# Turning the keys before the array sees them: gated slot attention on one core, keys projected feature-first and turned back over DRAM

## The chip, the cores and the metric

One core of a Trainium2 chip. The metric is device time in microseconds (us) of one launch: the median of three runs is 1430.35 us (1430.33 to 1430.42).

## The reference, cut to what matters

Input: 4 batches of 512 tokens, width 512. Sixteen heads with keys and values of 128 and 64 slots each. An attention over slots is followed by a layer norm, a 512 x 512 linear layer and a second layer norm (both with the residual). All in float32.

```
q, k   = rope(hs @ Wq.T), rope(hs @ Wk.T)          # per head, 128 features
v, g   = hs @ Wv.T, hs @ Wg.T
s      = clip(hs @ Ws1.T @ Ws2.T + bs2, -32, 32)   # 64 slots per head
z      = cumlogsumexp(s over tokens); es = exp(s); enz = exp(-z)
A      = where(causal, q @ k.T * scale, 0)
ok     = enz * (A @ es);  qv = softmax(ok over slots)
W2     = where(causal, (qv * enz) @ es.T, 0)
o      = W2 @ v
o_g    = rmsnorm(o) * g_norm_weight * silu(g)
x      = layernorm(hs + o_g @ Wo.T)
out    = layernorm(x + x @ (weight * scale).T + bias)
```

## The kernel before

**Tiling.** Heads go in 4 groups of 4, tokens in 16 chunks of 128, four chunks to a batch. A step does one chunk of one group; there are 64 steps, group by group, batch by batch, chunk c = 0 to 3 in a batch. Within a chunk the scores are a 128 x 128 block per head; what came before in the batch is carried in a state (es.T @ k and es.T @ v, `bank_c`, 64 slots x 256 columns per head), so the last chunk of a batch (c = 3) makes no state. Every projection is three products of rounded high and low halves (hi x hi, hi x lo, lo x hi) over four blocks of 128 input features. The step of chunk i works on chunk i and prepares the next: it projects V, the gate G and (before) K of chunk i + 1, and Q two chunks ahead. Every engine has its own hand-written order with semaphores; nothing reorders it. i is the step, n = i + 1.

**Q is projected turned, K is not.** `project_q` (L1055) keeps the weights in the array and streams two chunks (256 tokens) past them, for two of the four heads a step: features on partitions, tokens along the row, 24 matmuls of 256 columns. `project` (L1069) for K, V and G keeps the tokens in the array and streams 512 output columns: 12 matmuls of 512. So q comes out as the scores want it (features on partitions). K comes out with tokens on partitions, as the states want it; `rotate` (L752) applies rope on VectorE, `k_sum` (L486, GpSimd) adds the two halves into `kv`, TensorE turns the four heads (`transposes`, L1075, into `bank_a` or `bank_t`), and ScalarE copies them to `kT`.

**The order on TensorE in a step** (L1189): Q of chunk i + 2; ok.T products (L1221, L1225); K; two transposes of okT (L1245); the slot scores s (L1254); V; then in chunks 0 to 2: G, transposes of prob (L1271), of k (L1077), of es (L1087), W2 products (L1292, L1296), states (L1330), o (L1316), a state transpose (L1338), scores of the next chunk (L1103), output projection of chunk i - 1 (`project_out`, L1274, into `bank_t`). In chunk 3: prob, output projection into `bank_a`, W2, es, G, k, o, scores.

**VectorE** in a step (L927): add the output projection to its row (`add_part`), turn the 32 x 32 blocks of the normalised o (`turn_blocks`, L836), rope of q, scale okT, max and shift, rope of k, clip s, sums, the low half of oT (`low_oT`, L970), scale pT (L968), gate, mask of W2 (L843), running sums of es and their reciprocal (`make_enz`, L812), o times gate, sum of squares, variance, mask of the scores (`mask_a`).

**ScalarE** (L645): exp of prob; exp of s (`exp_s`); the high half of oT, copied from `oT_raw` once `oT_in` says that it has landed; V; tanh of G; copies of kT, es, the states; squares of o.

**The turn of o over DRAM.** VectorE's transpose turns 32 x 32 blocks only. `turn_o` (L400) on SyncE's queue (SP) puts the blocks in place: four DMAs of 64 KB write `o_blocks` to `o_scratch`, a wait for all of them, and one DMA of 256 KB reads it back as `oT_raw`. SP issues in the order of its program: hs of a later chunk, weights, the finished row of chunk i - 2 (`store_part`), `turn_o(i - 1)`, the next row to add to.

```
sp.dma_start(to[a], o_blocks[32 * a:32 * a + 32, :]...).then_inc(o_blocks_out, 16)   # four of these
sp.wait_ge(o_blocks_out, 64 * j)
sp.dma_start(oT_raw[:, :], o_dram).then_inc(oT_in, 16)
```

At a change of group the last batch loads the next weights, 1 MB each, into two raw buffers, and splits them into halves. In the last batch of the last group the second phase (layer norms and linear layer) is interleaved.

Of the kernel before, what the change touches and what calls it, by code (L numbers as in the profile page):

```python
# [21 lines left out]
P = 128  # L22
# [3 lines left out]
HG = 4  # L26
# [20 lines left out]
for name, width in (("cos", CB * 64), ("sin", CB * 128), ("cos_q", T), ("sin_q", T), ("keep", P), ("identity", P), ("gnorm", 1), ("one", 1), ("u_own", 1), ("u_hi", 1), ("w_own", 1), ("w_hi", 1),  # L47
                    ("ws2", HEADS * M)):
    start = sum(stop - first for first, stop in SMALL.values())
    SMALL[name] = (start, start + width)  # L50
# [4 lines left out]
def gated_slot_attention_block(nc, hs_cols, hs_rows, w_groups, ws1, small_in, ffn_w, ffn_scale, ffn_bias, out):  # L55
    with ExitStack() as ctx:
# [13 lines left out]
        o_dram = nc.dram_tensor("o_scratch", (P, F), F32, kind="Internal").ap()  # L70
# [9 lines left out]
        small = sb("small_ops", SMALL_COLS)  # L80
        cos_t, sin_t, cos_q, sin_q, keep, ident, gn, one_row, u_of_own, u_of_hi, w_of_own, w_of_hi, ws2_raw = [small[:, a:b] for a, b in SMALL.values()]
# [10 lines left out]
        masked, o_sq, kT = [sb(n, F)[:, :] for n in ("masked", "o_sq", "kT")]  # L92
# [9 lines left out]
        qT = [sb(f"qT{s}", HG * 2 * P) for s in range(2)]  # L102
        rope_a, rope_b = sb("rope_a", F), sb("rope_b", F)
        esT = sb("esT", H)
# [8 lines left out]
        o_blocks, oT_raw = sb("o_blocks", F), sb("oT_raw", F)  # L113
# [44 lines left out]
        def quarters(t):  # L158
# [4 lines left out]
            (qT[0][:, 0:D], kv[0][:, 0:D], kv[1][:, 0:D], qT[0][:, D:2 * D]), (kT, kv[0][:, D:2 * D], kv[1][:, D:2 * D], o_sq), (gate[0], gate[1], masked, rope_a))]  # L163
# [4 lines left out]
        for name in ("first", "second"):  # L168
# [18 lines left out]
        w_hi_made, w_lo_made, wk_lo_made, wo_hi_made, wo_lo_made = [  # L187
            sem(n) for n in ("w_hi_made", "w_lo_made", "wk_lo_made", "wo_hi_made", "wo_lo_made")]
# [3 lines left out]
        kT_mm, pT_mm, ok_mm, oT_mm, s1_mm = [sem(n) for n in ("kT_mm", "pT_mm", "ok_mm", "oT_mm", "s1_mm")]  # L192
        s1_made, k_states_made = sem("s1_made"), sem("k_states_made")
        q_turned, q_summed, k_turned, k_summed = [sem(n) for n in ("q_turned", "q_summed", "k_turned", "k_summed")]
        kT_made, v_made, states_made, a_masked, w2_masked = [
            sem(n) for n in ("kT_made", "v_made", "states_made", "a_masked", "w2_masked")]
        th_made, gate_made, s_clipped, es_made, esT_made, cumsT_made = [
            sem(n) for n in ("th_made", "gate_made", "s_clipped", "es_made", "esT_made", "cumsT_made")]
        o_blocks_made, o_blocks_out, oT_in = [sem(n) for n in ("o_blocks_made", "o_blocks_out", "oT_in")]
        ok_scaled, ok_maxed, ok_shifted, prob_made, prob_summed, pT_made = [  # L200
# [22 lines left out]
        def out_is_late(c):  # L223

            return c < CB - 1
# [7 lines left out]
        def kT_bank(c):  # L233
            return bank_a if out_is_late(c) else bank_t
# [27 lines left out]
        def next_raw_in(m, g):  # L262

            return g * 3 + (2 if m == WK else 3) if SLOT[m] == 0 else g * 2 + (1 if m == WQ else 2)
# [5 lines left out]
                     [o_sq, o_gated[:, :], states[:, :], gate[1]]]  # L270
# [38 lines left out]
        def turned_blocks(t):  # L309
            return t[:, :].rearrange("p (a h x) -> p h a x", h=HG, x=32)  # L310
# [28 lines left out]

        def kv_of(slot, which):  # L340
            return kv[slot].rearrange("p (h e x) -> p h e x", e=2, x=P)[:, :, which, :]
# [7 lines left out]
        def _(sp):  # L349
# [22 lines left out]
            sp.dma_start(small[:, 0:TABLE_COLS], small_in[:, 0:TABLE_COLS]).then_inc(const_in, 16)  # L372
# [3 lines left out]
            sp.dma_start(small[:, TABLE_COLS:], small_in[:, TABLE_COLS:]).then_inc(ws2_in, 16)  # L376
# [7 lines left out]
            sp.wait_ge(k_mm, 1)  # L384
# [14 lines left out]

            def turn_o(j):  # L400
                sp.wait_ge(o_blocks_made, j)
                to = o_dram.rearrange("(b r) (a x) -> a r b x", r=32, x=P)
                for a in range(4):
                    sp.dma_start(to[a], o_blocks[32 * a:32 * a + 32, :].rearrange("r (b x) -> r b x", x=P)
                                 ).then_inc(o_blocks_out, 16)
# [3 lines left out]
            def step(u, g, b, c, last, left):  # L409
# [22 lines left out]
                if c and i > 2:  # L432
                    store_part(i - 2)
# [1023 lines left out]
```

## Time and profile before

| | before |
|---|---|
| median of three runs | 1430.35 us |
| the profiled execution's own time | 1429.93 us |
| its span, first to last instruction | 1428.1 us |
| busy: PE / DVE / POOL / ACT | 96% / 72% / 31% / 30% |
| mean granted TensorE clock | 0.998 |
| DMA, mean over the span | 82 GB/s |

PE is TensorE, PEld its weight loads, DVE VectorE, ACT ScalarE, POOL GpSimd, SP SyncE's DMA queue. Matmuls overlap, so the time that a run of them takes is read from start to start, not from the sum of their durations.

### The profile page before, as it was taken

The numbers are of one execution on the slowest core, as the hardware profiler recorded it, in microseconds if no ns is written. First come the engines' busy times: TensorE is split into PE (matmuls) and PEld (weight loads), VectorE is DVE, ScalarE is ACT, GpSimd is POOL, SyncE is SP. The second block draws the span as 40 slices with busy tenths as digits, with TensorE's granted clock in tenths as the row PEclk, the third lists the DMA queues.
The fourth block names the chain that finished last, engine by engine and source line by source line (L and its number), as shares of the span: only waits on it lengthen the run. The fifth ranks groups of instructions, "written<-read, shape, count | busy, mean of one in ns | idle before, by whom it ended". The sixth has DMA issues, their size and how long they took to land.

```text
span 1428.1 us, 22753 instructions
## 1 busy us (share of the span) xinstructions
PE 1370.6 (96%) x8944; PEld 1134.3 (79%) x8944; DVE 1027.7 (72%) x1808; ACT 428.4 (30%) x857; POOL 443.6 (31%) x376
## 2 busy tenths in 40 slices
PE   7899999999999999999999999999999999999988
PEld 5788888788787878878778887887787788888766
DVE  6877776677876767667876766667777666767777
ACT  5322322233222322223332222223323222322346
POOL 2222232233332322223433222323432322232245
PEclk9999999999999999999999999999999999999999
DMA  6121221233221122123322212222321221222233
GB/s 247 31 67 57 62 75 55 91 101 111 89 75 53 61 74 74 52 89 134 106 65 67 74 53 67 75 78 93 126 91 58 75 68 52 67 67 84 87 126 118
DMA packets 83192, 117.47 MB, mean 82 GB/s; under 512 B 9232, under 2 KB 41616, under 8 KB 80784
## 3 DMA queue, kind: packets, MB, share of 16 engines
q1 hardware_dynamic: 80496, 111.32, 24.4%
q10 hardware_dynamic: 2592, 4.72, 0.9%
q8 instruction: 71, 1.16, 0.3%
q14 instruction: 33, 0.27, 0.1%
HBM read 78.52 MB, written 37.49 MB: 81 GB/s over the span
## 4 chain that ended last, share of the span: by engine, by line
PE 76%; DVE 16%; issue 3%; POOL 3%; DMA 1%; ACT 1%; SPq 0%; POOLq 0%; ACTq 0%; DVEq 0%
PE bank_kg L1045 21%; PE bank_t L1045 9%; PE bank_qv L1045 8%; PE bank_wo L1316 4%; PE bank_a L1045 4%; PE bank_qv L1062 3%; PE bank_qv L1065 3%; PE bank_qv L1064 3%; PE bank_c L1330 3%; PE bank_a L1103 3%; PE bank_wo L1292 3%; PE bank_wo L1221 2%; DVE rope_b L774 2%; DVE oT L732 2%; DVE w_lo L732 1%
## 5 line engine op out<-in xcount | busy, mean ns | idle before, releaser
L513 POOL TENSOR_TENSOR rms<-var,minus_half 128x4 f32<-128x4 f32 x64 | 65.1, 1018 | 511.4 <-DVE var L1016 511.4
L1045 PE MATMUL bank_kg<-w_hi,hs_hi 128*128 128x512 f32 x504 | 207.3, 411 | 2.2 <-DVE w_lo L732 2.2
L1045 PE MATMUL bank_kg<-w_hi,hs_lo 128*128 128x512 f32 x504 | 199.1, 395 | 0.0
L1045 PE MATMUL bank_kg<-w_lo,hs_hi 128*128 128x512 f32 x504 | 198.8, 394 | 0.0
L672 ACT ACTIVATE prob<-prob 128x256 f32<-128x256 f32 x64 | 26.7, 418 | 536.6 <-DVE prob L953 536.6
L483 POOL TENSOR_TENSOR qT<-rope_a,rope_b 128x512 f32<-128x512 f32 x64 | 82.6, 1291 | 247.8 <-DVE rope_b L774 247.8
L1062 PE MATMUL bank_qv<-hs_hi,w_hi 128*128 128x256 f32 x496 | 140.4, 283 | 0.7 <-issue 0.7
L1065 PE MATMUL bank_qv<-hs_hi,w_lo 128*128 128x256 f32 x496 | 138.5, 279 | 0.0
L1064 PE MATMUL bank_qv<-hs_lo,w_hi 128*128 128x256 f32 x496 | 138.5, 279 | 0.0
L1045 PE MATMUL bank_t<-wo_hi,oT 128*128 128x512 f32 x376 | 128.6, 403 | 0.0
L488 POOL TENSOR_TENSOR kv<-rope_a,rope_b 128x512 f32<-128x512 f32 x64 | 82.5, 1289 | 137.8 <-DVE rope_b L762 137.8
L1045 PEld LDWEIGHTS bank_kg<-w_hi,hs_hi 128*128 128x128 f32 x504 | 94.4, 187 | 32.5 <-issue 13.4
L823 DVE RECIPROCAL enzT<-cumsT 128x256 f32<-128x256 f32 x64 | 112.2, 1753 | 2.2
L1045 PEld LDWEIGHTS bank_kg<-w_hi,hs_lo 128*128 128x128 f32 x504 | 94.7, 188 | 23.2
L477 POOL TENSOR_TENSOR hs_lo<-hs_raw,hs_hi 128x512 fp32r<-128x512 f32 x63 | 96.6, 1533 | 43.6 <-ACT hs_hi L551 43.6
L1045 PEld LDWEIGHTS bank_kg<-w_lo,hs_hi 128*128 128x128 f32 x504 | 94.7, 188 | 19.3
L1045 PE MATMUL bank_qv<-w_hi,hs_hi 128*128 128x512 f32 x252 | 100.1, 397 | 4.5 <-DVE w_lo L732 4.5
L1045 PE MATMUL bank_qv<-w_hi,hs_lo 128*128 128x512 f32 x252 | 100.0, 397 | 0.0
L1045 PE MATMUL bank_qv<-w_lo,hs_hi 128*128 128x512 f32 x252 | 99.9, 396 | 0.0
L1062 PEld LDWEIGHTS bank_qv<-hs_hi,w_hi 128*128 128x128 f32 x496 | 93.2, 188 | 2.7 <-issue 0.9
L1064 PEld LDWEIGHTS bank_qv<-hs_lo,w_hi 128*128 128x128 f32 x496 | 92.9, 187 | 1.8
L1065 PEld LDWEIGHTS bank_qv<-hs_hi,w_lo 128*128 128x128 f32 x496 | 93.3, 188 | 0.0
(212 smaller groups left out, 3008.8 us busy)
## 6 DMA issues: line engine op xcount, KB each, us to landing
w_raw<-w_groups SPq DMA_DIRECT2D x16, 1024.0 KB, 5.3
x_scratch<-part SPq DMA_DIRECT2D x64, 256.0 KB, 2.0
hs_raw<-hs_cols SPq DMA_DIRECT2D x63, 256.0 KB, 3.2
o_scratch<-o_blocks SPq DMA_DIRECT2D x252, 64.0 KB, 1.8
oT_raw<-o_scratch SPq DMA_DIRECT2D x63, 256.0 KB, 2.7
part<-x_scratch SPq DMA_DIRECT2D x48, 256.0 KB, 3.0
part<-hs_rows SPq DMA_DIRECT2D x16, 256.0 KB, 3.0
w_raw<-x_scratch SPq DMA_DIRECT2D x16, 256.0 KB, 3.0
```

Source lines behind the costliest of these rows:

```text
L477: pool.tensor_tensor(in_pair(hs_lo, j), tiles_of(hs_raw[(j - 1) % 2][:, :]), in_pair(hs_hi, j).bitcast(F32), ALU.subtract).then_inc(hs_lo_ ...
L483: pool.tensor_tensor(qT[pair % 2][:, F * half:F * half + F], rope_a[:, :], rope_b[:, :], ALU.add).then_inc(q_summed, 1)
L488: pool.tensor_tensor(kv_of(slot, 0), per_head(rope_a[:, :]), per_head(rope_b[:, :]), ALU.add).then_inc(k_summed, 1)
L513: pool.tensor_tensor(rms[:, :], var[:, :], minus_half[:, :], ALU.pow).then_inc(rms_made, 1)
L732: return dve.tensor_tensor(dst, src, hi.bitcast(F32), ALU.subtract)
L823: dve.reciprocal(enzT[:, :], cumsT[slot][:, :])
L1045: mm = pe.matmul(dst, x, y, start=start and n == 0, stop=stop and n == 2, **kw)
L1062: pe.matmul(out_cols, w_hi[WQ][:, w_cols], hi, start=k == 0 and x == 0, stop=False, skip_group_check=True)
L1064: pe.matmul(out_cols, w_hi[WQ][:, w_cols], lo, start=False, stop=False, skip_group_check=True)
L1065: mm = pe.matmul(out_cols, w_lo[WQ][:, w_cols], hi, start=False, stop=k == KT - 1, skip_group_check=True)
L1103: mm = pe.matmul(bank_a[:, P * h:P * h + P], kT[:, P * h:P * h + P], qT_of(n, h), start=True, stop=True)
L1316: mm = pe.matmul(o_of(h), masked[:, head], kv[now][:, 2 * P * h + P:2 * P * h + 2 * P], start=False, stop=True, skip_group_check=True)
```

## The change

1. K is projected like Q (`project_turned`): two chunks ahead, two heads a step, weights in the array, 24 matmuls of 256 columns. Rope works on features by partitions (`rotate`, as for q before), `k_sum` writes `kT` directly, now two buffers of two chunks. The four transposes on TensorE and the copy of kT on ScalarE go; the two old tables of rope go.
2. The states need k with tokens on partitions. In chunks 0 to 2 VectorE turns the 32 x 32 blocks of kT (`turn_k_blocks`) and SP puts them in place over a second scratch (`turn_k`): four writes, a wait, one read into `kv`. It stands in SP's queue ahead of `turn_o`. K and V lie in `kv` by blocks of 32 columns now.
3. On TensorE, G comes straight after V in every chunk. Chunks 0 to 2: prob, es, states, W2, scores, state transpose, o, output projection. Chunk 3: prob, es, output projection (into `bank_c`), W2, scores, o.
4. On ScalarE `exp_s` comes behind the copy of oT; es.T has two buffers. On VectorE rope of k comes before the max of ok; the mask of the scores and the reciprocal come before o times gate; in chunk 0 `turn_blocks` comes behind the scaling of okT. ok.T products wait for `o_gated_made` of the step before.
5. The next group's weights: K is loaded in chunk 0 with Q, G and V in chunk 2, ahead of that step's turns in SP's queue; GpSimd makes the low half of G.

```diff
@@ SP
+            def turn_k(n, slot):
+                sp.wait_ge(k_blocks_made, n)
+                for a in range(4):
+                    sp.dma_start(by_block(k_dram, a), rows_of_block(k_blocks, a)).then_inc(k_blocks_out, 16)
+                sp.wait_ge(k_blocks_out, 64 * n)
+                sp.dma_start(kv[slot][:, 0:F], k_dram).then_inc(k_in, 16)
...
                 if c == 0 and last:
                     load_w(WQ, g + 1)
-                if c == 3 and last:
+                    load_w(WK, g + 1)
+                if c == 2 and last:
                     sp.wait_ge(wk_lo_made, g + 1)
                     load_w(WG, g + 1)
-                if c and i > 2:
+                    w_split(g * 4 + 1, g * 2 + 1)
+                    load_w(WV, g + 1)
+                if i > 2:
                     store_part(i - 2)
+                if has_state(c):
+                    turn_k(carried(u, c), c % 2)
                 if i > 1:
                     turn_o(i - 1)
@@ GpSimd
+            def k_sum(n):
+                pair, half = half_of(n)
                 pool.wait_ge(k_turned, n)
+                pool.tensor_tensor(kT[pair % 2][:, F * half:F * half + F], rope_a[:, :], rope_b[:, :], ALU.add
+                                   ).then_inc(k_summed, 1)
...
+                if i + 2 <= STEPS:
+                    k_sum(i + 2)
@@ ScalarE
+                if last and c == 1:
+                    act.wait_ge(k_mm, i + 2)
+                    w_split(WK, next_raw_in(WK, g))
                 if not left:
                     tick(2, 2)
-                if left:
-                    exp_s((c + 1) % 2, n)
                 if i > 1:
...
                     from_bank(per_block(oT_hi), turned_blocks(oT_raw), oT_in, 16 * (i - 1), oT_hi_made)
                 if left:
-                    from_bank(kv_of((c + 1) % 2, 1), per_head(bank_qv[:, :]), v_mm, n, v_made)
+                    exp_s((c + 1) % 2, n)
+                    from_bank(all_v((c + 1) % 2), per_block(bank_qv[:, :]), v_mm, n, v_made)
@@ VectorE
+            def turn_k_blocks(j, n):
+                dve.wait_ge(k_summed, 2 * ((j - 1) // 2) + 2)
+                if n > 1:
+                    dve.wait_ge(k_blocks_out, 64 * (n - 1))
+                dve.transpose(blocks_first(k_blocks[:, :]),
+                              of_chunk(kT, j).rearrange("p h (b x) -> p h b x", x=32)).then_inc(k_blocks_made, 1)
...
-                if c and i > 2:
-                    add_part(i - 2, bank_t)
-                if i > 1:
-                    turn_blocks(i - 1)
+                if i > 2:
+                    add_part(i - 2, bank_t if c else bank_c)
+                if has_state(c):
+                    turn_k_blocks(i, carried(u, c))
                 if last and c == 3:
                     w_split_half(WV, g * 4 + 3, 0)
+                if i > 1 and c:
+                    turn_blocks(i - 1)
                 if i + 2 <= STEPS:
-                    dve.wait_ge(k_summed, i)
-                    rotate_q(i + 2, bank_qv)
+                    rotate_q(i + 2, bank_qv, k_summed, i + 1)
...
                 dve.scalar_tensor_tensor(okT, okT_acc, SCALE, enzT[:, :], ALU.mult, ALU.mult).then_inc(ok_scaled, 1)
+                if i > 1 and not c:
+                    turn_blocks(i - 1)
...
+                if i + 2 <= STEPS:
+                    rotate_k(i + 2, bank_kg, q_summed, i + 2)
                 dve.wait_ge(ok_mm, i)
...
+                if left:
                     make_gate((c + 1) % 2, n)
+                    sum_es((c + 1) % 2, n, c == CB - 1)
...
+                mask_w2(i)
+                if left:
+                    mask_a(n)
+                    invert_sums((c + 1) % 2, n)
...
                 dve.wait_ge(o_squared, i)
                 dve.tensor_tensor(by_parity(o_gated[:, :]), paired(1), by_parity(gate[c % 2]), ALU.mult
                                   ).then_inc(o_gated_made, 1)
@@ TensorE
+            first_turned(WQ, (bank_qv, bank_a), q_mm)
+            first_turned(WK, (bank_kg, bank_c), k_mm)
...
+                if i > 1:
+                    pe.wait_ge(o_gated_made, i - 1)
...
+                    project_turned(WK, i + 2, bank_kg).then_inc(k_mm, 1)
...
+                if left:
+                    pe.wait_ge(esT_made, i)
+                    turn_es(nxt, n)
+                if has_state(c):
+                    pe.wait_ge(k_in, 16 * carried(u, c))
                     for h in range(HG):
...
+                else:
+                    project_out(bank_c)
...
+                if has_state(c):
+                    scores(n)
                     pe.wait_ge(k_states_made, carried(u, c))
...
+                elif left:
                     scores(n)
...
+                if has_state(c):
                     project_out(bank_t)
```

## Rows read from the trace of the kernel before

**Rows 1.** The page, busy time and share of the span of each engine.

```profile
PE 1370.6 (96%) x8944; PEld 1134.3 (79%) x8944; DVE 1027.7 (72%) x1808; ACT 428.4 (30%) x857; POOL 443.6 (31%) x376
```

**Rows 2.** Waits of PE: engine, line, what for, us in total, times, longest.

```profile
PE bank_a L1045 <- DVE oT L732: 19.5, 16, 3.0
PE bank_wo L1292 <- DVE pT L968: 10.2, 10, 1.4
...
PE bank_qv L1045 <- DVE w_lo L732: 4.5, 3, 1.5
PE bank_wo L1245 <- DVE okT L943: 4.2, 16, 0.3
```

**Rows 3.** Chain of waits, 524 to 562 us: start, duration, what.

```profile
549.78 2.80 PE bank_kg L1045 x12
...
552.81 0.44 PE bank_a L1077 x4
...
556.43 0.89 PE bank_a L1103 x8
```

**Rows 4.** Timeline of PE, 518 to 553 us: start, duration, what [idle before].

```profile
518.67 0.28 PE L1062 MATMUL bank_qv<-hs_hi,w_hi 128*128 128x256 f32 x1
...
521.59 0.66 PE L1221 MATMUL bank_wo<-masked,es 128*64 128x128 f32 x8
...
542.54 0.66 PE L1221 MATMUL bank_wo<-masked,es 128*64 128x128 f32 x8
...
546.43 0.44 PE L1245 MATMUL bank_wo<-small_ops,okT 128*128 128x128 f32 x2 [0.24 <-DVE okT L943]
...
552.42 0.38 PE L1271 MATMUL bank_t<-small_ops,prob 128*128 128x128 f32 x2
```

**Rows 5.** Timeline of DVE around the change of batch, 534 to 546 us.

```profile
534.30 0.69 DVE L845 TENSOR_TENSOR masked<-bank_wo,small_ops 128x512 f32<-128x512 f32 x1 [0.41 <-PE bank_wo L1296]
...
535.91 1.75 DVE L823 RECIPROCAL enzT<-cumsT 128x256 f32<-128x256 f32 x1
...
539.43 0.69 DVE L1011 TENSOR_TENSOR o_gated<-bank_wo,gate 128x512 f32<-128x512 f32 x1 [0.64 <-ACT o_sq L703]
...
540.75 0.16 DVE L1016 SCALAR_TENSOR_TENSOR var<-sum_sq,eps_sum 128x4 f32<-128x4 f32 x1
...
543.22 0.71 DVE L841 STREAM_TRANSPOSE o_blocks<-o_gated 128x512 f32<-128x512 f32 x1 [1.71 <-POOL o_gated L515]
543.86 0.65 DVE L771 TENSOR_TENSOR rope_a<-bank_qv,small_ops 128x512 f32<-128x512 f32 x1
...
545.95 0.42 DVE L943 SCALAR_TENSOR_TENSOR okT<-bank_wo,enzT 128x256 f32<-128x256 f32 x1
```

**Rows 6.** Timeline of SP's queue, 290 to 550 us.

```profile
331.02 1.77 SPq L404 DMA_DIRECT2D o_scratch<-o_blocks  x4
335.40 0.34 SPq L407 DMA_DIRECT2D oT_raw<-o_scratch  x1
...
543.96 1.77 SPq L404 DMA_DIRECT2D o_scratch<-o_blocks  x4
547.06 0.34 SPq L407 DMA_DIRECT2D oT_raw<-o_scratch  x1
```

**Rows 7.** Timeline of ACT, 549 to 550 us.

```profile
549.41 0.42 ACT L583 ACTIVATE es<-s_clip 128x256 f32<-128x256 f32 x1 [1.17 <-DVE s_clip L804]
549.76 0.63 ACT L551 ACTIVATE oT<-oT_raw 128x512 fp32r<-128x512 f32 x1
```

**Rows 8.** The operations on tile pT: who waited for it (us, times).

```profile
  PEld bank_wo L1292: 19.0, 48
```

**Rows 9.** DMA issues: count, KB each, median us to landing.

```profile
w_raw<-w_groups SPq DMA_DIRECT2D x16, 1024.0 KB, 5.3
```

**Rows 10.** Timeline of PE at the start, 15 to 19 us.

```profile
15.16 0.61 PE L1145 MATMUL bank_a<-hs_raw,w_raw 128*128 128x128 f32 x4
15.60 3.60 PE L1131 MATMUL bank_kg<-w_raw,part 128*128 128x512 f32 x8
```

More of the change, by code:

```diff
@@ L1036, in _ @@
             tick(5, 1)
[L1037 removed]
+            add_part(STEPS, bank_a)
             last_phase(dve, 4, tick, begin=6, before=2 * LAST)
@@ L1072, in project @@
                                  cols((w_hi[m], w_lo[m]), F * k, F), start=k == 0, stop=k == KT - 1)
-                return mm
-            def transposes(src, dst, apart=P):
-                for h in range(HG):
-                    mm = pe.transpose(dst[:, P * h:P * h + P], src[:, apart * h:apart * h + P], ident)
                 return mm
@@ L1265, in step, with project_out @@
                     project(WV, bank_qv, n).then_inc(v_mm, 1)
[L1266 to L1274 removed]
+                def project_out(dst):
                     if c == 1 and b == 0:
@@ L1306, in project_gate @@
                     project(WG, bank_kg, n).then_inc(g_mm, 1)
-                def turn_k():
-                    pe.wait_ge(k_summed, n)
-                    transposes(kv[nxt], kT_bank(c), apart=2 * P).then_inc(kT_mm, 1)
-                def o_products():
-                    pe.wait_ge(w2_masked, i)
-                    for h in range(HG):
-                        head = slice(P * h, P * h + P)
-                        mm = pe.matmul(o_of(h), masked[:, head], kv[now][:, 2 * P * h + P:2 * P * h + 2 * P], start=False, stop=True,
-                                       skip_group_check=True)
-                    mm.then_inc(o_mm, 1)
@@ L1320, in step @@
-                if out_is_late(c):
-                    project_gate()
-                    turn_prob()
-                    turn_k()
+                pe.wait_ge(prob_made, i)
+                if i > 2:
+                    pe.wait_ge(part_made, i - 2)
+                for r in range(2):
+                    mm = pe.transpose(bank_t[:, P * r:P * r + P], prob[:, P * r:P * r + P], ident)
+                mm.then_inc(pT_mm, 1)
+                if left:
                     pe.wait_ge(esT_made, i)
@@ L1332, in step @@
                                        start=c == 0 and h < 2, stop=True, skip_group_check=True)
                     mm.then_inc(states_mm, 1)
-                    o_products()
+                else:
+                    project_out(bank_c)
+                pe.wait_ge(pT_made, i)
+                pe.wait_ge(esT_made, i)
+                if left:
+                    pe.wait_ge(s_clipped, n)
+                for h in range(HG):
+                    rows, at = slice(64 * (h % 2), 64 * (h % 2) + 64), slice(P * (h // 2), P * (h // 2) + P)
+                    mm = pe.matmul(w2_of(h), esT[now][rows, at], pT[rows, at], start=True, stop=True)
@@ L1335, in step @@
+                if c:
+                    for h in range(HG):
+                        rows, at = slice(64 * (h % 2), 64 * (h % 2) + 64), slice(P * (h // 2), P * (h // 2) + P)
+                        mm = pe.matmul(o_of(h), pT[rows, at], s2_of(h), start=False, stop=False,
+                                       skip_group_check=True)
+                mm.then_inc(w2_mm, 1)
+                if has_state(c):
+                    scores(n)
                     pe.wait_ge(k_states_made, carried(u, c))
```

423 lines of the change are left out of this document (176 added, 247 removed).

## The prediction

> **What bounds the kernel now.** I read the page first: TensorE is busy for 96% of the span and VectorE for 72% [rows 1], so the array's work and the holes in it make the time. The waits of TensorE come next [rows 2]. The reader is to see that they are few: 19.5 us for the low half of oT, 16 times; 10.2 us for pT; 4.5 us for V's low weights, 3 times; 4.2 us for okT, 16 times. Then the chain of waits [rows 3] gives the price of a run of matmuls from end to end: 2.80 us for a projection of twelve, 0.44 us for the four transposes of k, 0.89 us for eight score matmuls (as many as o has). What the change can win is the transposes and those holes. What it can lose is decided by whether its new work on VectorE and on SP's queue ends before the array asks for it.
>
> **The change part by part.**
>
> *K turned.* Twelve matmuls of 512 columns take 2.80 us [rows 3]. Q is projected today in the new form; from its first matmul to the ok products it takes 21.59 - 18.67 = 2.92 us, the small gap at the end included [rows 4]. So K costs the same to 0.1 us: taken as nothing.
>
> A page speaks against this. The Trainium skill, "TensorE: Matmul & The Clock Gate", section "Back-to-back issue gap", holds that spacing is set by the weight load and the stream together and gives 131 ns sustained at 512 columns and 81 ns at 128. By it, with an estimate of 98 ns at 256 on the line between, K would go from 1.57 to 2.35 us a step, 48 us in 62 steps. The trace disagrees: 2.80 / 12 = 233 ns and 2.92 / 24 = 122 ns a matmul.
>
> *The transposes of k* leave TensorE: 64 x 0.44 = **-28.2**. The copy of kT leaves ScalarE, which is busy for 30% [rows 1]; nothing.
>
> *Chunk 3.* G's 2.80 us now stand between V and the output projection, so the low half of oT is there in time. Of the 19.5 us, the longest wait (3.0) is in the last step and one of the others is behind the loop; the other 14, at 16.5 / 15 = 1.1 each, go: **-15.4**. What is late next there is W2's mask, below.
>
> *V's low weights at a change of group.* The load comes a chunk sooner; VectorE's first half of the split still stands in front of rope. I take 1.2 of each 1.5: **-3.6**; bounds 0 and -4.5.
>
> *pT.* The 10.2 us belong to steps in which VectorE splits weights or the second phase runs; that work still stands ahead of pT. Nothing, with bounds -5 and +5.
>
> *W2 to o.* In chunk 3 the scores (0.89) stand between them. VectorE's mask takes 0.69 [rows 5], about 0.9 with its semaphores: just covered. In chunks 0 to 2 the state transpose comes on top.
>
> *The new chain into chunk 0.* Here I follow VectorE, SP and ScalarE in order, from the moment at which the mask of chunk 3's W2 begins (time 0); all durations from the same place of the old trace, where the order was shorter. The mask of the scores can start at 0.95, when they are out, and takes 0.65; the reciprocal takes 1.75, to 3.35; from o times gate to the variance is 40.75 - 39.43 = 1.32, and 0.16 to its end: 4.8. `add_part`, an operation of the mask's size, ends at 5.5. Now the new transpose of k's blocks: from the start of such a transpose to SP's first write is 43.96 - 43.22 = 0.74 [rows 5, 6], so 6.2. From first write to the issue of the read back is 47.06 - 43.96 = 3.10 [rows 6]: 9.3. SP holds `turn_o` until then; after the 0.34 of that issue its own four writes start at 9.7 and the read at 12.8. From that issue to ScalarE's copy of oT is 49.76 - 47.06 = 2.70 [rows 6, 7]: 15.5. The copy takes 0.63 and `exp_s`, which now stands behind it, 0.42 [rows 7]: es at **16.5**. Before, `exp_s` did not wait for oT.
>
> The array in the same time: o needs the mask (0.9) and 0.89 more, so q starts at 1.8 and the ok products at 4.7 [rows 4]. From these to the okT transposes is 46.43 - 42.54 = 3.89, of which 0.24 is a wait: 8.35. VectorE reaches okT after the transpose (0.64), rope of q and okT (45.95 - 43.86 = 2.09, then 0.42): 8.7, so the array waits 0.35 instead of 0.26: 15 x 0.1 = **+1.4**. From there to the transposes of prob is 52.42 - 46.43 = 5.99 [rows 4], to those of es 0.22 more (half of 0.44): **14.9**. es is 1.6 us late. Three of the fifteen such steps have the low-rank pair in front (8 matmuls at 0.12, 0.94 us), and wait 0.66. 12 x 1.6 + 3 x 0.66 = **+21.2**. Behind es on ScalarE stand V's copy, tanh and the copy of es.T, and for these VectorE waits ahead of W2's mask: o late as well, between nothing and a mask's 0.69; I take 0.3: **+4.5**.
>
> *The same chain in chunks 1 and 2.* From the start of q: `add_part` done at 0.9, write 1.6, read 4.7, writes of o 5.1, read 8.2, copy 10.9, es 12.0. The array asks at 2.92 + 3.65 + 0.45 (the second half of the ok products, like half the scores) + 5.99 + 0.22 = 13.2. Hidden, with 1.2 us to spare; if that cover goes, 31 steps pay. In chunk 3 no k is turned. k itself is read back at about 7.4 (chunk 0: 12.0 on its own clock) and wanted by the states after es: hidden.
>
> *W2 behind the states.* Weight loads wait 19.0 us for pT, 48 times [rows 8], of which the array feels only the end; now the states stand in between. Bounds 0 and -19; I take 0.08 each, the most that fits between two starts: **-4**.
>
> *Weights in chunk 2.* G and V, 1 MB at 5.3 us each [rows 9], stand ahead of the writes of k on SP's queue, three times. Bounds: nothing, if they are through when the writes come; 10.6 - 1.2 = 9.4 each, if all of it lies ahead. They are issued when the splits of chunk 1 are done, some 2 us before the step, so most is over; 1 each: **+3**.
>
> *VectorE's rope of k* is 0.6 us longer and the new transpose 0.7, on 14.4 + 1.3 of some 20 us a step; the max of ok comes 2 us later, and prob is still ready ahead of V's and G's end. Nothing.
>
> *Start and end.* Chunk 2's keys are projected at the start: four runs of 0.44 a block, four blocks, 7.1 us where K took 3.53 [rows 10]: +3.6. The loop has one K less: -2.8. Step 63 has neither q nor K over its turns: 1.2 - 2.92 - 2.8 = 4.5 us short. Together **+5**.
>
> Sum: -28.2 - 15.4 - 3.6 - 4 + 1.4 + 21.2 + 4.5 + 3 + 5 = -16.1. From the profiled execution's 1429.93 (span 1428.1 and 1.8 around it): 1413.8; the median of the runs lies 0.4 above it: **1414**.
>
> **The rivals.**
>
> *A, the forecast: faster, and half of the gain given back in chunk 0.* 1414, between 1400 and 1427.
>
> *B: chunk 0 waits for nothing.* If oT lands 1.6 us sooner than I reckon (transfers of k and o that overlap better, a VectorE ahead of me), 27.1 of the loss goes: 1387. Against it: the 3.10 us are mostly issue (1.77) and landing of the last write; neither shrinks.
>
> *C: the round trip is longer, and chunks 1 and 2 wait too. Slower.* One place, SP's two turns in series; o's writes now run while k is read. The old trace has a turn with 35.40 - 31.02 = 4.38 instead of 3.10 [rows 6]. Each x us more costs 15x + 31 (x - 1.2). At x = 1.2 that is 18 us and the gain is gone; with 1.28, one such write in every step, 21.7: 1436. For it: two more 256 KB trips a step. Against it: DMA has much room, and the slow turn is rare.
>
> *D: no change.* The gain of 51 us met by as much waiting, between A and C: 1427 to 1433.
>
> *E: the twelve more weight loads show.* K turned loads weights 24 times instead of 12. A load is busy for 1134.3 / 8944 = 0.127 us [rows 1]; were the additional ones all exposed, that is 1.5 us in each of 62 steps, 94 us: 1508. Against it: Q has the same shapes and operands, and its 24 loads are covered [rows 4]. The Trainium skill's rule above ("TensorE: Matmul & The Clock Gate", "Back-to-back issue gap") is of this kind; by its figures the loss is an estimated 48 us.
>
> **How the numbers follow.** A 0.5, B 0.2, C 0.21, D 0.08, E 0.01. No change means within 0.2%, 2.9 us, about what a measurement of this kernel can tell: 1427.5 to 1433.2. A and B are faster but for a sliver of A: 0.68. Same: D and that sliver, 0.1. Slower: C and E, 0.22. The range from 1387 (B) to 1438 (C with one slow write a step) leaves 1 in 10 on either side. A's own range is 1400 to 1427.
>
> **What would show it.** In the profile after: no transposes of k; K's rows like Q's; the wait for oT's low half gone from chunk 3's output projection. In chunk 0 of each batch, the transposes of es (or their weight load) waiting some 1.6 us for es, whose exp stands right behind a copy of oT that waits for its DMA; in chunks 1 and 2 no such wait. SP's o writes should start about 0.4 us after the read of k, some 3.5 us after k's first write. The prediction is wrong if those es waits are absent (B), if they stand in chunks 1 and 2 (C), or if o waits for W2's mask by more than a few tenths in every step.

## The result: slower by 3.7%

The changed kernel takes 1483.61 us, the median of four runs (1480.85 to 1486.28), against 1430.34 us of the kernel before, run beside it. The ratio is 1.0372, 95% interval 1.0353 to 1.0392. Forecast were 1414 us and a range that ended at 1438; the time lies outside it, and on the other side.

The profiled execution took 1484.26 us, its span is 1482.5. First the page of the kernel after, busy time of each engine, then the clock of its core (us of the span, mean granted TensorE clock):

```profile
PE 1376.1 (93%) x9476; PEld 1171.6 (79%) x9476; DVE 1066.6 (72%) x1853; ACT 386.1 (26%) x793; POOL 458.1 (31%) x379
```

```profile
core 0: 1482.5 us, clock 0.976
```

TensorE's share has fallen from 96% [rows 1] to 93%. Its idle time is 1482.5 - 1376.1 = 106.4 us, against 1428.1 - 1370.6 = 57.5 before: 48.9 more. And although the transposes of k, 28.2 us by the forecast, are gone, it is busy for 5.5 us longer. The second row says why: at a mean granted clock of 0.976, the clock holds back (1 - 0.976) x 1482.5 = 35.6 us, against (1 - 0.998) x 1428.1 = 2.9 before. So the 54.4 us by which the span grew are 48.9 us more of holes (idle time of TensorE between its first and last instruction) and some 33 us of clock, less some 28 us of gain. The clock is printed to a thousandth, so each such loss is good to 0.7 us. Nothing in the prediction speaks of the clock.

The waits of TensorE in the kernel after:

```profile
PE bank_e L1081 <- ACT es L607: 44.7, 28, 3.1
PE bank_wo L1313 <- DVE pT L1002: 14.0, 10, 1.5
PE bank_wo L1335 <- DVE w_and_sq L859: 9.9, 4, 3.8
...
PE bank_wo L1243 <- DVE okT L959: 4.6, 3, 2.2
PE bank_c L1043 <- DVE oT L744: 4.4, 1, 4.4
PE bank_e L1325 <- ACT states L575: 3.1, 3, 1.4
...
PE bank_a L1043 <- DVE oT L744: 1.4, 1, 1.4
```

The wait for oT, 19.5 us [rows 2], is down to 4.4 + 1.4: 13.7 us less, where 15.4 were forecast. In its place stand 44.7 us for es, where 21.2 were forecast. By the timeline, 15 of the 28 are in chunk 0 of a batch, from 1.5 to 3.1 us each, 35.3 together; 13 more, 9.4 us, are in chunks 1 and 2. The wait for W2's mask (`w_and_sq`) is new: 9.9 us, nearly all in three places.

**One chunk 0, step by step.** VectorE's mask of W2 in the chunk before and its turn of o's blocks, then SP's queue, ScalarE and TensorE in the kernel after (start, duration):

```profile
468.08 0.69 DVE L859 TENSOR_TENSOR w_and_sq<-bank_wo,small_ops 128x512 f32<-128x512 f32 x1 [2.34 <-PE bank_wo L1317]
...
476.42 0.70 DVE L855 STREAM_TRANSPOSE o_turning<-o_gated 128x512 f32<-128x512 f32 x1
```

```profile
474.10 1.81 SPq L425 DMA_DIRECT2D k_scratch<-k_blocks  x4
477.22 0.34 SPq L427 DMA_DIRECT2D kv<-k_scratch  x1
477.61 1.87 SPq L418 DMA_DIRECT2D o_scratch<-o_turning  x4
481.27 0.34 SPq L420 DMA_DIRECT2D o_turning<-o_scratch  x1
```

```profile
483.94 0.63 ACT L575 ACTIVATE oT<-o_turning 128x512 fp32r<-128x512 f32 x1 [2.97 <-DMA o_turning<-o_scratch]
484.48 0.40 ACT L607 ACTIVATE es<-s_clip 128x256 f32<-128x256 f32 x1
```

```profile
482.57 0.38 PE L1291 MATMUL bank_t<-small_ops,prob 128*128 128x128 f32 x2
485.02 0.41 PE L1081 MATMUL bank_e<-small_ops,es 128*128 128x128 f32 x2 [2.07 <-ACT es L607]
```

Measured from the start of the mask, with the forecast in brackets: k's first write 6.0 (6.2), k's read 9.1 (9.3), o's first write 9.5 (9.7), o's read 13.2 (12.8), oT's copy 15.9 (15.5), es 16.8 (16.5), the array ready for it at 14.7 (14.9). The order of events is the forecast one to 0.4 us. o's turn, from first write to read, takes 3.66 us, where [rows 6] have 3.10. Over the kernel after, the median of that turn is 3.63 us in the 46 steps in which k's read is issued just ahead of it, and 3.13 in the 17 others; before it was 3.11 in 63.

**The clock.** Busy time of each engine in three stretches of 4 us of the kernel after, around another chunk 0, where the array waited 3.10 us for es up to 1177.19 (columns: stretch, length, PE, PEld, DVE, ACT, POOL busy, granted clock, DMA share, GB/s):

```profile
1170.00:1174.00 4.00, 4.00 (x19) 2.97 (x17) 2.49 (x7) 0.42 (x1) 1.30 (x1) 1.00 0.42 107
1174.00:1178.00 4.00, 0.90 (x5) 0.51 (x6) 1.03 (x2) 1.89 (x5) 0.00 (x0) 0.90 0.61 197
1178.00:1182.00 4.00, 4.00 (x27) 2.71 (x26) 2.20 (x5) 1.06 (x4) 0.00 (x0) 0.67 0.00 0
```

The array is busy at the full clock, then idle for most of 4 us, and the granted clock falls to its lower level, 1.2 of 2.4 GHz, for part of the last stretch, while the array is busy again. The eight matmuls of the states, 1.08 us elsewhere in this kernel, took 1.98 there. Such a fall costs 1.7 us, or twice that where it lasts twice as long (four of them). There are 16 before the end of the span, and seven stand at a chunk 0's wait for es, the others at waits for the mask, pT, okT or oT, or in the start. Each begins in such a wait or at most 1.4 us behind it. Not every hole has one: the wait of 2.95 us that ended at 567.73 has none behind it.

### The profile page after: what moved, and what is told of

It reads as the page before. It is cut to its first block, busy times and chain, and to the rows that moved or that the text cites. A ratio compares the mean times of both kernels' runs of the same rounds, so it can differ in the third digit from the quotient of the medians.

```text
span 1482.5 us, 24100 instructions
## 1 busy us (share of the span) xinstructions
PE 1376.1 (93%) x9476; PEld 1171.6 (79%) x9476; DVE 1066.6 (72%) x1853; ACT 386.1 (26%) x793; POOL 458.1 (31%) x379
## 4 chain that ended last, share of the span: by engine, by line
PE 58%; DMA 16%; DVE 11%; SPq 7%; issue 4%; ACT 3%; POOL 1%; POOLq 0%; DVEq 0%; ACTq 0%
PE bank_t L1043 9%; PE bank_kg L1043 6%; PE bank_qv L1043 6%; DMA o_turning<-o_scratch 6%; DMA o_scratch<-o_turning 5%; PE bank_a L1097 5%; DMA k_scratch<-k_blocks 4%; PE bank_wo L1335 3%; SPq L418 3%; SPq L425 3%; PE bank_c L1043 3%; PE bank_wo L1313 3%; PE bank_c L1300 3%; PE bank_kg L1061 2%; PE bank_qv L1061 2%
## 5 line engine op out<-in xcount | busy, mean ns | idle before, releaser
L1061 PE MATMUL bank_kg<-hs_hi,w_hi 128*128 128x256 f32 x496 | 145.6, 294 | 0.0
L1064 PE MATMUL bank_kg<-hs_hi,w_lo 128*128 128x256 f32 x496 | 138.6, 279 | 0.0
L1063 PE MATMUL bank_kg<-hs_lo,w_hi 128*128 128x256 f32 x496 | 138.5, 279 | 0.0
L504 POOL TENSOR_TENSOR kT<-rope_a,rope_b 128x512 f32<-128x512 f32 x64 | 83.3, 1302 | 136.5 <-DVE rope_b L772 136.5
L744 DVE TENSOR_TENSOR oT<-o_turning,oT 128x512 fp32r<-128x512 f32 x63 | 43.5, 690 | 103.6 <-ACT oT L575 103.6
L1043 PE MATMUL bank_kg<-w_hi,hs_hi 128*128 128x512 f32 x252 | 100.0, 397 | 2.7 <-DVE w_lo L744 2.7
L1061 PEld LDWEIGHTS bank_kg<-hs_hi,w_hi 128*128 128x128 f32 x496 | 93.0, 188 | 10.6 <-issue 10.6
L1043 PE MATMUL bank_kg<-w_hi,hs_lo 128*128 128x512 f32 x252 | 99.8, 396 | 0.0
L1043 PE MATMUL bank_kg<-w_lo,hs_hi 128*128 128x512 f32 x252 | 99.6, 395 | 0.0
```

The lines of the kernel that those rows point to most:

```text
L504: pool.tensor_tensor(kT[pair % 2][:, F * half:F * half + F], rope_a[:, :], rope_b[:, :], ALU.add).then_inc(k_summed, 1)
L1043: mm = pe.matmul(dst, x, y, start=start and n == 0, stop=stop and n == 2, **kw)
L1061: pe.matmul(out_cols, w_hi[m][:, w_cols], hi, start=k == 0 and x == 0, stop=False, skip_group_check=True)
L1063: pe.matmul(out_cols, w_hi[m][:, w_cols], lo, start=False, stop=False, skip_group_check=True)
L1064: mm = pe.matmul(out_cols, w_lo[m][:, w_cols], hi, start=False, stop=k == KT - 1, skip_group_check=True)
```

## The experiments

Each ratio is to the kernel before, run beside on the same chip (medians 1430.9 to 1432.7 us). "Clock" is (1 - mean granted clock) x span of the profiled execution, as above: 35.6 us for the kernel after, 31.1 to 38.6 over its four runs.

**e1_exp_first: the place of the exp.** `exp_s` back ahead of oT's copy.

```diff
+                if left:
+                    exp_s((c + 1) % 2, n)
                 if i > 1:
...
-                if left:
-                    exp_s((c + 1) % 2, n)
```

> The next chunk's exp of s_clip stands ahead of the copy of the turned o on ScalarE again, as in the kernel before; all else as in the kernel after. Theory 'the whole chain is late' (o's turn returns late, and both the exp and, on VectorE, the low half of oT stand ahead of what the array asks for): the waits for es (44.7 us, 28 times) go, but in chunk 0 the low half of oT still stands ahead of pT on VectorE, so W2 waits there for pT some 2 us and chunk 0 gains 0.7 us at most; the waits in chunks 1 to 3 (0.3 to 1.3 us each, 13 times) go. 1468 to 1480 us, and the waits for pT rise from 14 to 35 us or more. Rival 'the place of the exp alone': the es waits go and nothing takes their place, 1483.6 - 44.7 - up to 30 of the low clock that followed them, 1405 to 1440 us.

1467.59 us, ratio 1.0269 (1.0237 to 1.0301). The waits for es are gone; the first row of the waits of e1_exp_first is

```profile
PE bank_wo L1314 <- DVE pT L1003: 46.1, 28, 4.7
```

The wait went one operand further: 44.7 us for es became 32 more for pT, which VectorE makes behind oT's low half. Clock 35.2. The whole chain is late, not the exp alone; the time is 0.4 us under what that theory gave.

**e2_oT_behind: take o's turn off what the array asks for.** exp first; in chunks 0 to 2 oT's high copy behind the states' copies, its low half behind W2's mask.

```diff
@@ ScalarE
...
                     copy(state_of(states, 1), state_of(bank_c, 1)).then_inc(states_made, 1)
+                    high_oT()
@@ VectorE
...
                 mask_w2(i)
+                if has_state(c):
+                    low_oT()
```

> In chunks 0 to 2 the exp stands first, the high copy of the turned o behind the copies of the states on ScalarE, and its low half behind the masked W2 on VectorE: nothing that the array asks for before W2 stands behind o's turn any more; o's turn and k's turn on SP stay as they are. Theory 'es and pT are late because of o's turn, and the holes pull TensorE's clock down': the waits for es (44.7 us) go without new ones for pT, and of the 34.6 us that the granted clock takes (sum of one minus the granted clock over the span) at least half goes: 1405 to 1430 us. Rival 'the clock falls for another reason': 1435 to 1445 us, with the loss to the clock still near 30 us. Rival 'the output projection, now waiting for oT, takes the hole over': a wait for oT of 1 to 3 us in each chunk 0, 1445 to 1475 us.

1414.84 us, ratio 0.9898 (0.9866 to 0.9929): 69 us less than the kernel after, and 1% faster than the kernel before. No wait for es, 0.3 us for pT; clock (1 - 0.988) x 1411.3 = 16.9 (in its slowest run 29.8). 44.7 + 13.7 + 18.7 = 77 us went, and a wait for oT came, in three places that e8_low_behind_mask looks at:

```profile
PE bank_t L1055 <- DVE oT L750: 9.6, 3, 3.2
```

The first theory holds.

**e3_filled: is it the idling that costs clock?** Products that nobody reads, in the hole.

```diff
+                if c == 0 and i > 1:
+                    for x in range(16):
+                        pe.matmul(bank_c[:, 0:2 * P], w_hi[WG][:, 0:P], hs_hi[0][:, 0:2 * P], start=True, stop=True,
+                                  skip_group_check=True)
                 if left:
                     pe.wait_ge(esT_made, i)
                     turn_es(nxt, n)
```

> The kernel after, with 16 more products of 256 columns (0.118 us each by the kernel's own of this shape, 1.9 us) ahead of the transposes of es in each chunk 0 but the first; their result is used by nothing. They fill the hole and take no time from it where it is 2 us or longer. Theory 'the clock falls because the array stood idle': the seven falls that follow a hole of chunk 0 (1.7 or 3.4 us each, some 15 us) go, those of the other chunks stay, and the time falls by 10 to 16 us to 1467 to 1474 us although work is added. Rival 'the clock falls for another reason': the loss to the clock stays near 34.6 us and the time is 1483 to 1487 us.

1472.54 us, ratio 1.0285 (1.0266 to 1.0305): 11.1 us less than the kernel after, with 240 more matmuls. Clock (1 - 0.983) x 1471.4 = 25.0, 10.6 less. The seven falls at chunk 0's waits for es are gone; the nine that are left before the end of the span stand at other waits.

**e10_es_late_before: make the hole in the kernel before.** Nothing of the change; in chunk 0 the exp is made late, ten times over.

```diff
...
+                if left and late:
+                    act.wait_ge(s_clipped, n)
+                    for x in range(9):
+                        act.activation(es[(c + 1) % 2][:, :], s_clip[:, :], ACT.Exp).then_inc(again, 1)
+                        act.wait_ge(again, 9 * (u - 1) + x + 1)
+                    exp_s((c + 1) % 2, n)
```

> The kernel before, with nothing of the change: in each chunk 0 but the first, ScalarE makes the exp only behind oT's copy and v's copy, and makes it ten times, one after the other, with the same result, so that es comes some 5.5 us later and the array, which had 3.25 us to spare, stands some 2 to 2.6 us. Theory 'the clock falls because the array stood': 15 holes cost 30 to 39 us, and several of them are followed by a fall of the granted clock (before: one fall in the whole span): 8 to 20 us more, 1470 to 1490 us, sum of one minus the granted clock 11 to 25 us. Rival 'the falls belong to something else in the changed kernel': the sum stays at 3.5 us, 1460 to 1470 us.

1479.63 us, ratio 1.0328 (1.0305 to 1.0352). Its waits for es and the clock around one of them, by stretches as above:

```profile
PE bank_e L1095 <- ACT es L584: 35.1, 15, 3.1
```

```profile
1180.00:1184.00 4.00, 1.03 (x8) 0.70 (x6) 0.42 (x1) 3.75 (x10) 0.00 (x0) 0.98 0.00 0
1184.00:1188.00 4.00, 3.90 (x22) 2.44 (x23) 2.69 (x5) 1.64 (x5) 0.00 (x0) 0.59 0.00 0
1188.00:1192.00 4.00, 4.00 (x28) 3.57 (x27) 3.26 (x5) 1.71 (x5) 1.00 (x1) 1.00 0.00 0
```

Holes of 1.7 to 3.1 us, 15 times, are 35.1 us, and the clock holds back (1 - 0.986) x 1481.6 = 20.7 instead of 2.9: 52.9 of the 53.5 us by which the span grew. In its other three runs the clock holds back 13.3 to 17.7. Ten of the 15 holes have a fall right behind them. With e3_filled this shows that idling is enough to take the clock, without anything else of the change. The Trainium skill describes this kind of loss ("TensorE: Matmul & The Clock Gate", section "HAM oscillation — how this bites in real kernels"): an array that waits for data once a tile starts the next tile at the lower clock. The trace agrees in part: here it happened behind ten of fifteen waits, of 1.7 to 3.1 us.

**e12_exp_behind_oT: the move of the exp by itself.** The kernel before with `exp_s` behind oT's copy, nothing else.

> The kernel before with one move alone: ScalarE's exp of s behind the copy of oT, as the change has it, and k still turned by the array. Theory 'the move costs only because o's turn is late': in the kernel before oT has landed when ScalarE comes to it, es comes 0.6 us later and the array had 3.25 us to spare; no change, 1428 to 1434 us, no waits for es. Rival 'the move costs by itself': waits for es, 1440 us or more.

1429.11 us, ratio 0.9988 (0.9977 to 0.9999), within what was expected, and no wait for es. Behind a punctual oT the move costs nothing.

**e4_writes_first and e5_k_step_ahead: k's turn on SP.** e4 issues k's and o's writes, then o's read, then k's. e5 turns k a step earlier; ScalarE's order is that of the change in both.

```diff
@@ e5, SP
...
-                if has_state(c):
-                    turn_k(carried(u, c), c % 2)
...
                 load_x(i % 2, hs_rows[i - 1] if i <= CHUNKS else x_dram[i])
+                if left and has_state((c + 1) % CB):
+                    turn_k(next_carried(u, c), (c + 1) % 2)
```

> On SP both turns' writes stand ahead of both reads, and o's read ahead of k's; all else as in the kernel after. Theory 'o's writes are slow because k's 256 KB are being read beside them': from o's first write to the issue of its read 3.1 us again instead of 4.28, es some 1.5 us earlier in chunk 0, the waits for es fall from 44.7 to 10 to 20 us, with some falls of the clock less: 1435 to 1460 us; a wait for k by the states of up to 0.5 us in each chunk 0 may come. Rival 'a turn on SP takes 4.3 us with whatever stands beside it, and only the 0.4 us of issue ahead of o are won': the waits for es fall by 6 us, 1470 to 1478 us.

> The kernel after, with k of each chunk turned a step earlier: VectorE's block turn behind the sums of the probabilities of the step before, SP's four writes and read behind that step's loads. ScalarE's order stays (oT's copy ahead of the exp). Theory 'k's turn in the same step makes o's late, on SP by its 3.1 us of write and read and by its read beside o's writes': o's writes begin about 1.1 us earlier and its write-to-read turn takes near 3.1 instead of 4.28 us, so es comes 2.3 us earlier; the waits for es fall from 44.7 to 5 to 15 us and the low clock with them: 1425 to 1448 us. Rival 'k's transfers only meet others elsewhere': es waits above 25 us, 1455 to 1480 us.

e4: 1440.19 us, ratio 1.0053 (1.0035 to 1.0070); e5: 1432.78, ratio 0.9999 (0.9984 to 1.0014). Their waits for es, e4 and then e5:

```profile
PE bank_e L1091 <- ACT es L617: 20.8, 15, 2.5
```

```profile
PE bank_e L1090 <- ACT es L614: 14.4, 15, 1.9
```

The median turn of o is 3.26 us in e4 and 3.13 in e5, against 3.63 in the kernel after behind a read of k: k's 256 KB in flight cost 0.4 to 0.5 us. The 4.28 us for which e4's expectation looks are something else: the turn is over 4 us in 13 of 63 steps in e4, in the kernel after and before alike, and in 8 in e5. e4's wait at the chunk 0 of 554.97 is still 2.26 us, behind a turn of 4.23. What makes a turn slow is open. And k's turn is only a part of what makes es late. In the chunk 0 shown above, VectorE began to turn o's blocks only 0.8 us before the read of k was issued; in e5, with neither k's blocks nor k's turn ahead, o's first write comes 8.5 us after the mask in the same step instead of 9.5, and 14.4 us of waiting for es stay. What remains to explain them is the changed order of VectorE and ScalarE (o's blocks behind okT, the exp behind oT's copy); each by itself, without k's turn, was not tried.

**e6_both: e2 and e5 together.**

> k turned a step earlier (as in e5_k_step_ahead) and, in chunks 0 to 2, oT's copies behind the states' copies and the masked W2 (as in e2_oT_behind, 1414.8 us). If the order of e2_oT_behind has already taken o's turn off everything that the array asks for, an earlier turn of o is worth nothing more: 1408 to 1418 us. If the waits for oT in the chunk behind the first of a batch that changes weights (9.6 us in three) come from o's turn being late, they go: 1398 to 1408 us; if they come from VectorE's late mask ahead of it, they stay.

1416.06 us, ratio 0.9895 (0.9872 to 0.9917), no different from e2. Where nothing urgent stands behind oT, o's turn may be late. The waits for the mask (11.6) and for oT (9.5) stay: they do not come from SP.

**e8_low_behind_mask: the wait for the mask.** In chunk 1 of a batch that changes weights, VectorE's two running sums of es, the scans, take 5.15 us instead of 0.89 (as in e8 below), beside GpSimd's low half of WK. VectorE, GpSimd and TensorE there in the kernel after:

```profile
331.70 5.15 DVE L822 TENSOR_TENSOR_SCAN cumsT<-ones,cumsT,esT 128x128 f32<-128x128 f32 x2
336.77 0.66 DVE L859 TENSOR_TENSOR w_and_sq<-bank_wo,small_ops 128x512 f32<-128x512 f32 x1
```

```profile
331.94 4.62 POOL L509 TENSOR_TENSOR w_lo<-w_raw,w_hi 128x2048 fp32r<-128x2048 f32 x1
```

```profile
337.48 2.06 PE L1335 MATMUL bank_wo<-kv,w_and_sq 128*128 128x128 f32 x8 [3.77 <-DVE w_and_sq L859]
```

e8 is e2 with GpSimd waiting for the mask first:

```diff
                     if last and c == 1:
+                        pool.wait_ge(w2_masked, i)
                         low_part(WK, g * 4 + 2, wk_lo_made)
```

> e2_oT_behind, and in chunk 1 of a batch that changes weights GpSimd's low half of WK (4.6 us) starts only when VectorE has masked W2, not beside VectorE's second scan. Theory 'the scan is held up until GpSimd's long operation ends' (the scan took 4.67 instead of 0.47 us beside it): the scan takes 0.47 us, the wait for the mask (11.2 us, nearly all in three such chunks), that for oT behind it (9.6 us in three) and one or two falls of the clock for each go: 1382 to 1398 us. Rival 'the scan is slow there for its data or for the loads': the scan stays near 4.7 us, 1412 to 1417 us.

1413.67 us, ratio 0.9870 (0.9849 to 0.9891): no gain over e2. The scans are short again and the mask's wait is 0.2 us: the theory has the cause right, though the time is that of its rival. VectorE's scans in e8, then GpSimd and VectorE right behind them:

```profile
324.78 0.89 DVE L829 TENSOR_TENSOR_SCAN cumsT<-ones,cumsT,esT 128x128 f32<-128x128 f32 x2
```

```profile
326.35 4.50 POOL L509 TENSOR_TENSOR w_lo<-w_raw,w_hi 128x2048 fp32r<-128x2048 f32 x1 [1.34 <-DVE w_and_sq L866]
```

```profile
326.52 4.88 DVE L751 TENSOR_TENSOR oT<-o_turning,oT 128x512 fp32r<-128x512 f32 x1 [0.24 <-ACT oT L576]
```

and the wait for oT went from 9.6 to 20.7 us:

```profile
PE bank_t L1056 <- DVE oT L751: 20.7, 6, 3.7
```

Now oT's low half (0.69 us by itself) stands until GpSimd's operation ends. The 9.6 us that e2 had are of the same kind and not, as I had expected, a consequence of the late mask. VectorE and GpSimd in e2, a chunk later, beside the low half of WG:

```profile
348.26 0.69 DVE L865 TENSOR_TENSOR w_and_sq<-bank_wo,small_ops 128x512 f32<-128x512 f32 x1 [0.44 <-PE bank_wo L1329]
349.50 4.05 DVE L750 TENSOR_TENSOR oT<-o_turning,oT 128x512 fp32r<-128x512 f32 x1 [0.55 <-ACT oT L575]
```

```profile
348.48 4.52 POOL L509 TENSOR_TENSOR w_lo<-w_raw,w_hi 128x2048 fp32r<-128x2048 f32 x1 [5.24 <-ACT w_hi L575]
```

The Trainium skill has this as a rule ("SBUF — State Buffer", section "Who interferes with whom"): a VectorE instruction with two inputs in SBUF contends with a GpSimd instruction that reads SBUF, and the lock between them is exclusive. The trace agrees: the scan and oT's low half have two such inputs and stood until GpSimd was done; the mask of W2, with one input in a PSUM bank, took its 0.69 us with GpSimd's operation beginning inside it.

**e9_low_in_four: e6, and GpSimd's low halves in four operations of 512 columns.**

```diff
-                pool.tensor_tensor(w_lo[m][:, :], w_raw[SLOT[m]][:, :], w_hi[m][:, :].bitcast(F32), ALU.subtract
-                                   ).then_inc(made, 1)
+                for k in range(KT):
+                    at = slice(D * k, D * k + D)
+                    op = pool.tensor_tensor(w_lo[m][:, at], w_raw[SLOT[m]][:, at], w_hi[m][:, at].bitcast(F32), ALU.subtract)
+                op.then_inc(made, 1)
```

> e6_both (1416 us), and GpSimd's low halves of WK and WG are made in four operations of 512 columns each instead of one of 2048 (4.6 us). In e8_low_behind_mask the long operation had only moved VectorE's stand from the scan (4.67 us) to oT's low half (4.88 us). Theory 'VectorE is held until the GpSimd operation that runs beside it ends': it now stands 1.2 us at most at a time, the waits for the mask (11.6 us in three batches), for oT (9.5) and for okT (6.0) behind it fall by more than half together, and the falls of the clock behind them go in part: 1393 to 1405 us. Rival 'VectorE stands for the whole of the four operations, one after the other': 1412 to 1418 us.

1387.92 us, ratio 0.9687 (0.9664 to 0.9709): 43 us less than the kernel before, and 5 us under the range expected. Page, waits of TensorE, and VectorE at the place shown above, of e9:

```profile
PE 1351.0 (97%) x9476; PEld 1159.8 (84%) x9476; DVE 1046.4 (75%) x1853; ACT 387.3 (28%) x793; POOL 461.3 (33%) x397
```

```profile
PE bank_qv L1162 <- DMA w_raw<-w_groups: 6.3, 1, 6.3
PE bank_wo L1266 <- DVE okT L974: 6.1, 3, 2.7
...
PE bank_wo L1358 <- DVE w_and_sq L874: 1.9, 4, 0.6
...
PE bank_wo L1336 <- DVE pT L1023: 0.6, 1, 0.6
```

```profile
324.49 1.92 DVE L837 TENSOR_TENSOR_SCAN cumsT<-ones,cumsT,esT 128x128 f32<-128x128 f32 x2
326.33 0.66 DVE L874 TENSOR_TENSOR w_and_sq<-bank_wo,small_ops 128x512 f32<-128x512 f32 x1
326.92 1.10 DVE L759 TENSOR_TENSOR oT<-o_turning,oT 128x512 fp32r<-128x512 f32 x1
```

The same two scans take 1.92 us and oT's low half 1.10. The wait for the mask is 1.9 us and that for oT in the loop is gone; that for okT, which the expectation put in the same group, stays. Whether the kernel before would gain from the four operations too was not tried.

**e11_order_and_four: e2 with the four operations, k turned in its own step.**

> e2_oT_behind with GpSimd's low halves in four operations, that is e9_low_in_four (1387.9 us) with k turned in its own step as in the kernel after. If o's turn has no reader left that it makes wait, k's turn ahead of it on SP costs nothing: 1386 to 1394 us. If the turn still costs, through the output projection or through the loads behind it: 1395 to 1405 us.

1389.47 us, ratio 0.9705 (0.9686 to 0.9723). Within 1.6 us of e9: what counts is the order and the shorter GpSimd operations, not k's earlier turn.

**e7_chunk3_alone: the reorder of chunk 3 without the turned keys.** On the kernel before, where weights don't change, G's projection ahead of the transposes of prob and the output projection.

```diff
                 else:
+                    early = left and not last
+                    if early:
+                        project_gate()
                     turn_prob()
                     project_out(bank_a)
...
-                        project_gate()
+                        if not early:
+                            project_gate()
                         turn_k()
```

> The kernel before with one part of the change alone: in the last chunk of a batch, where the weights don't change, the gate's projection stands ahead of the transposes of the probabilities and the output projection, so that the 1.0 us wait for oT is filled (15.4 us in sixteen such chunks, of which this edit reaches twelve). Theory 'this part is sound, the loss is in the turn of k': 12 x 0.96 = 11.5 us less, 1418 to 1424 us. Rival 'a new wait for the probabilities or for the gate takes the place': 1428 to 1435 us.

1431.37 us, ratio 0.9999 (0.9988 to 1.0010): the rival. Its waits of TensorE and one place of its timeline:

```profile
PE bank_wo L1245 <- DVE okT L943: 14.1, 19, 1.2
...
PE bank_a L1045 <- DVE oT L732: 5.8, 4, 2.9
```

```profile
545.54 0.44 PE L1245 MATMUL bank_wo<-small_ops,okT 128*128 128x128 f32 x2 [1.21 <-DVE okT L943]
```

13.7 us of waiting for oT went, and 9.9 us came some 16 us later in the program, at okT, which the array had awaited for 0.24 us there [rows 4]. VectorE, which stands 1.71 us for GpSimd in that stretch before [rows 5] and in e7 alike, is not ahead of the array by then, and the chain over both sets the pace.

## Why the prediction was wrong, by its own steps

**The gains were right.** *The transposes of k*: gone, and K turned costs TensorE no more (from its first matmul to the first one behind it 2.94 us by the median, before 2.90); e9's busy time is 19.6 us under [rows 1], with 11 us more of clock in it: (1 - 0.990) x 1387.4 - 2.9. *Chunk 3*: -13.7 at oT, for -15.4; the 14 waits went, but the one in the last step grew from 3.0 to 4.4. e7 shows that this edit by itself would have been repaid at okT; in the changed kernel that wait is 4.6 for 4.2. Which of its other edits prevents it wasn't tried. Without the losses the forecast put in for es, o and the weights (21.2, 4.5, 3), its sum is -44.8, 1385 us; e9, in which those waits are mostly removed, measures 1387.9. That the two are so close is partly luck: e9 also lost 9.6 us of waiting for pT (10.2 to 0.6), for which the forecast had nothing, and pays 11 us of clock.

**The step that failed first is "the new chain into chunk 0", in its size.** Its order and place were right, and its cause was one of two: VectorE's later turn of o's blocks, which it did not count, holds o nearly as long (e5). It gave 21.2 us, 1.4 a step; measured are 35.3, 2.36 a step. Of the 0.95 between them, 0.7 is o's turn, which takes 3.81 us on average in these fifteen steps and was taken as 3.10 from a trace in which no k was read beside it; 0.2 is the array, which came sooner in the step shown. *The same chain in chunks 1 and 2* had 1.2 us to spare, "hidden": it cost 9.4 us in 13 steps, in 12 of which k's turn or o's took over 4 us. In all, the forecast's terms for waits come to 7.1 us more of holes; measured are 48.9.

**What it missed altogether is what a hole does to the clock.** Some 33 us, put at nothing without a reason, and more than the gain from the transposes. In e10 each us of hole brought 0.5 us of clock in the profiled execution and, if its holes were the same, an estimated 0.3 to 0.4 in the other three; in the kernel after 0.67 (33 for 48.9 us more of idle time). Without the clock's share the changed kernel would have come out at an estimated 1451, still slower: the holes alone decide the sign, the clock the size. The trace of before held a faint hint: the one fall before its last microseconds stands behind a wait of 1.5 us for weights. Two waits like it, and one of 3.0 us, have none.

**Rival C named a part of the mechanism** (o's writes while k is read, chunks 1 and 2 as well), with 1.28 us more a turn, for 1436. The turn grew by 0.5, so by C's own price of 15x the loss was 8 us. C was right on the direction and the place, too low in its total; its price, too, lacked the clock.

**Smaller terms.** *GpSimd's low half of WK*, now beside the scans, wasn't in the sum: it cost 9.7 us of waiting for W2's mask; *o late behind es*, +4.5, isn't seen beyond these. *W2 behind the states*, -4: no gain seen, 3.1 us of new waits for the states instead. *pT*: +3.8, within its bounds. *V's low weights*, -3.6: -1.5 (4.5 to 3.0). *okT*, +1.4: +0.4. *Start and end*, +5: the first transposes of okT come 6.0 us later, and 2.9 more lie behind the last, with a fall of the clock in the start. *Weights in chunk 2*, +3: not measured by itself.

## What to carry to other kernels

Before a load or a turn is put ahead of another on one queue, look at what stands behind its reader on the in-order engines: here the copy of oT held up the exp, which the array needed at once; putting it behind everything more urgent was worth 69 us, an earlier turn nothing on top of that. Price the clock with a recurring hole of TensorE, and check with the granted clock by stretches: the holes of 1.7 to 3.1 us in e10 cost 0.3 to 0.5 us of clock a us. A wait that is removed or moved is a gain only if the next operand is ready too: e1, e7 and e8 each took a wait away and found it again one operand on.

## What the runs showed of the hardware that I had not expected

Filling idle time of TensorE with an estimated 28 us of useless products (240 of 0.118 us) made the kernel 11 us faster (e3_filled). Two scans of 0.89 us took 5.15 beside a GpSimd operation of 4.62 us, and 0.69 us of subtraction took 4.88; with GpSimd's operation in four pieces they took 1.92 and 1.10. One turn in five of 256 KB over DRAM (four writes, a wait) takes over 4 us instead of 3.1, before the change as after; no run shows why. The clock fell right behind one wait of TensorE of 1.44 us (to 675.18, for pT) and not behind another of 2.95 (to 567.73, for es), both in the kernel after.
